# Moving score products ahead of the experts' second products, and pairing those, in a retention and mixture-of-experts layer on eight cores

## The chip, the cores and the metric

The kernel runs on the 8 cores of one Trainium2 chip. Each core has its own two batch rows of the input (2 of 16, 512 tokens of 128 features) and all weights; the cores exchange nothing. The metric is the device time in microseconds of the slowest core; the median of several runs counts.

## What is computed

The reference normalises the input (layer norm over 128 features), and adds two branches to it. One is a retention (attention without softmax, 16 heads of 8 features, with a fixed decay by distance, group norm over each head and an output projection). The other is a mixture of 8 experts that is applied in two loops, each with its own RMS norm and its own routing.

```python
x = L0_attn_x                                   # 16 x 256 x 128
xn = _layernorm(x, axis=-1)
x = x + _L0_attn_ref(xn, ...) + _L0_ffn_ref(xn, ...)

# _L0_attn_ref
attn = jnp.einsum('bihd,bjhd->bhij', q, k) * decay[None] / scale
y = jnp.einsum('bhij,bjhd->bihd', attn, v)      # then a group norm per head, then @ W_o.T

# _L0_ffn_ref
for _ in range(LOOPS):                          # 2
    zn = _rmsnorm(z, norm_w)
    x = zn.reshape(T, D)
    combine = _combine_weights(x, w_macro, w_micro)
    h = jax.nn.silu(jnp.einsum('td,efd->tef', x, w1))
    y = jnp.einsum('tef,edf->ted', h, w2)
    mixed = jnp.einsum('ted,te->td', y, combine)
    z = z + mixed.reshape(B, S, D)
```

## The kernel before

Every engine has its own program, written out by hand, and works it off in order; they meet through semaphores. There are two rounds `r`, one for each loop of the mixture, each with 16 steps `s`.

- `up s` (`expert_up`, lines 441 to 443; `half_up` for steps 0 and 1): one half of one expert's first product, three products of 512 columns into one of two banks. ScalarE applies silu to it (`hidden`, line 666) and frees the bank. An `up` waits until the bank of two steps ago has been read.
- `down e` (`expert_down`, with `down_tile` in lines 469 and 471): the second product of expert `e`, four token tiles with two products each, into bank `down[e % 2]`; each of these is two entries in the trace, so an expert has eight pairs of entries. VectorE multiplies each tile by its routing weight and adds it (`weigh`, line 797, one instruction a tile). Experts 0 to 5 are done in the steps that `PE_AT["down"]` names. Experts 6 and 7 are done in `ending`, in two halves of two tiles each, partly in banks of others: tiles 2 and 3 of expert 6 go into `score[0]`.
- The retention of the two batch rows `b` is spread over the steps. In round one: projections in steps 2 and 3, keys and values in 4 and 5, and `state b` (line 528) in steps 6 and 7. `state b` needs `k0` of VectorE (`ret_k0`, line 905, in VectorE's steps 4 and 5) and copies of ScalarE.
- The scores: sixteen `score` products (line 543), of 512 columns each, eight for each batch row, into two banks in turn. VectorE multiplies each with the decay (`ret_mask`, line 919, here mask n for score n), which frees the bank: score n waits for mask n-2. Numbered through, scores 0 to 7 belong to batch row 0, 8 to 15 to row 1. Scores 8 and 9 run at the start of round two, 10 and 11 in its step 4, 12 and 13 in step 7, 14 and 15 in step 8.
- `ret_av` (line 557) multiplies the masked scores by the values: for batch row 0 between the rounds, for row 1 in step 10 of round two. `ret_head_mean` (line 569) and `ret_out` (line 574) end a batch row.
- Between the rounds the chain is: last `weigh` of round one, square sum (line 774), GpSimd's power (line 997), normalising (line 780), transposes on TensorE (line 411), copies of ScalarE and VectorE, first `up` of round two.
- The router of each round is a chain of 24 small operations on VectorE (lines 828 to 891), each waiting for the one before it, in VectorE's steps 0 to 3.

TensorE's `others(r, s)`, behind each `up s`, does what is due in this step, in a fixed order: logits, down, project, keys and values, state, score, values, head mean, output. VectorE's `others` has an order of its own: router, weight parts, weigh, parts, `k0`, state, masks, moments, attention. The tables at the top of the file say what is due when:

```python
"state": ((0, 6), (0, 7)),
"down": ((0, 6), (0, 7), (0, 9), (0, 10), (0, 13), (0, 14),
         (1, 7), (1, 8), (1, 10), (1, 11), (1, 13), (1, 15)),
"score": ((0, 12), (0, 12), (0, 13), (0, 13), (0, 14), (0, 14), (0, 15), (0, 15),
          (0, K + 1), (0, K + 1), (1, 4), (1, 4), (1, 7), (1, 7), (1, 8), (1, 8)),
```

Of the kernel before, what the change touches and what calls it, by code (L numbers as in the profile page):

```python
# [29 lines left out]
TB = T // P  # L30
# [3 lines left out]
G = H // GH  # L34
# [8 lines left out]
K = E * FC  # L43
# [20 lines left out]
PE_AT = {  # L64
    "logits": ((0, 0), (0, 0), (1, 0), (1, 0)),
    "project": ((0, 2), (0, 3)),
    "keys_values": ((0, 4), (0, 5)),
    "state": ((0, 6), (0, 7)),
    "down": ((0, 6), (0, 7), (0, 9), (0, 10), (0, 13), (0, 14),
             (1, 7), (1, 8), (1, 10), (1, 11), (1, 13), (1, 15)),  # L70
    "score": ((0, 12), (0, 12), (0, 13), (0, 13), (0, 14), (0, 14), (0, 15), (0, 15),
              (0, K + 1), (0, K + 1), (1, 4), (1, 4), (1, 7), (1, 7), (1, 8), (1, 8)),
    "values": ((0, K), (0, K), (1, 10), (1, 10)),
    "head_mean": ((1, 3), (1, 12)),
# [27 lines left out]
def due(steps, now):  # L102

    return [n for n, at in enumerate(steps) if at == now]
# [56 lines left out]
def wait(eng, sem, value):  # L161

    if value > 0:
        eng.wait_ge(sem, value)
# [3 lines left out]
ENDING = ((LAST - 1, 0), (LAST - 1, 1), (LAST, 0), (LAST, 1), (LAST - 1, 2), (LAST - 1, 3), (LAST, 2), (LAST, 3))  # L168
# [10 lines left out]
def acc_of(r, e, t):  # L179
    if e < WHOLE:  # L180
        return (r * E + e) * TI + t + 1
    return (r * E + WHOLE) * TI + ENDING.index((e, t)) + 1
# [7 lines left out]
def program(nc, x, head, w_proj, w1, w2, tail, decay, out):  # L190
    qk_dram = nc.dram_tensor("query_key_parts", (BC, 2, GH, DH, COPIES, G, T), F32, kind="Internal").ap()

    with ExitStack() as ctx:
# [3 lines left out]
        def bank(name):  # L197
            return ctx.enter_context(nc.psum_tensor(name, [P, 512], F32))
# [7 lines left out]
        def head_of(name):  # L206
            return hd[:, HEAD[name][0]:HEAD[name][1]]
# [5 lines left out]
        half = head_of("minus_half")  # L213
# [53 lines left out]
        down = [bank(f"down{n}") for n in range(2)]  # L267
        score = [bank(f"score{n}") for n in range(2)]
# [135 lines left out]
        def _(pe):  # L404
# [15 lines left out]
            def logits(r, n):  # L420

                if r == 0 and n == 0:
                    pe.wait_ge(s_router_hi, 1)
                    pe.wait_ge(s_router_lo, 1)
                pe.wait_ge(s_zlo, BC * r + n + 1)
                for t in range(n * TB, (n + 1) * TB):
                    toks = slice(t * P, (t + 1) * P)
                    pe.matmul(mix[:, t * P:t * P + 2 * NR], zhi[:, toks], router_w[:],
                              start=True, stop=False, skip_group_check=True)
                    mm = pe.matmul(mix[:, t * P:t * P + NR], zlo[:, toks], router_w[:, 0:NR],  # L430
                                   start=False, stop=True, skip_group_check=True)
                mm.then_inc(s_logit, 1)
# [41 lines left out]
            def expert_down(r, e):  # L474
# [8 lines left out]
                    mm = down_tile(down[e % 2], e, t)  # L483
                mm.then_inc(s_down, 1)

            def ending(r, half):
                tiles = range(half * TB, (half + 1) * TB)
                if half == 0:
                    if r == 0:
                        pe.wait_ge(s_w2[NW - 1], 16)  # L490
                    pe.wait_ge(s_h, r * K + FC * LAST)
                    pe.wait_ge(s_acc, acc_of(r, WHOLE - 2, TI - 1))
                else:

                    pe.wait_ge(s_A, TB * G * (r + 1) - 1)
                for t in tiles:
                    mm = down_tile(ending_bank[LAST - 1, half], LAST - 1, t)
                mm.then_inc(s_down, 1)
                if half == 0:
                    pe.wait_ge(s_h, (r + 1) * K)  # L500
                else:
                    pe.wait_ge(s_acc, acc_of(r, WHOLE - 1, TI - 1))
                for t in tiles:
                    if t == TI - 1:
                        pe.wait_ge(s_acc, acc_of(r, LAST - 1, TB - 1))
                    down_tile(ending_bank[LAST, t], LAST, t).then_inc(s_down, 1)
# [24 lines left out]
            def ret_score(b, n):  # L531
                g, t = n // TB, n % TB
                toks = slice(t * P, (t + 1) * P)
                if n == 0:
                    pe.wait_ge(s_stack[b], 16 * (GH + 1))
                    if b == 0:
                        pe.wait_ge(s_parts_lo, 2)
                        pe.wait_ge(s_q1, BC)
                    else:

                        pe.wait_ge(s_acc, acc_of(0, LAST - 1, TI - 1))
                wait(pe, s_A, b * TB * G + n - 1)
                pe.matmul(score[n % 2][:, :], kstack[:, b, g, toks], qblk[:, :, b, g, toks], start=True, stop=True)\  # L543
                    .then_inc(s_score, 1)
# [33 lines left out]
            def others(r, s):  # L578
                for n in due(PE_AT["logits"], (r, s)):
                    logits(*divmod(n, BC))  # L580
                for n in due(PE_AT["down"], (r, s)):
                    expert_down(*divmod(n, WHOLE))
                for m in due(PE_AT["project"], (r, s)):
                    ret_proj(m)
                for b in due(PE_AT["keys_values"], (r, s)):
                    ret_kv(b)
                for b in due(PE_AT["state"], (r, s)):
                    ret_state(b)
                for n in due(PE_AT["score"], (r, s)):
                    ret_score(*divmod(n, TB * G))  # L590
                for n in due(PE_AT["values"], (r, s)):
                    if n % TB > 0:
                        ret_earlier(n // TB)
                    ret_av(*divmod(n, TB))
                for b in due(PE_AT["head_mean"], (r, s)):
                    ret_head_mean(b)
                for b in due(PE_AT["output"], (r, s)):
                    ret_out(b)
# [137 lines left out]
        def _(dve):  # L736
# [21 lines left out]
            def weights_low(g):  # L758
                dve.wait_ge(s_w1hi[g], 1)
                cols = slice(g * WG, (g + 1) * WG)  # L760
                dve.tensor_tensor(w1lo[:, cols, :], w1nat[:, cols, :], w1hi[:, cols, :].bitcast(F32), ALU.subtract)\
                    .then_inc(s_w1lo[g], 1)
# [149 lines left out]
            def ret_mask(b, n):  # L912
                g, t = n // TB, n % TB
                dve.wait_ge(s_score, b * TB * G + n + 1)
                if b == 0 and n == 0:
                    dve.wait_ge(s_decay, 16)
                if b > 0 and n < TB:
                    dve.wait_ge(s_av, TB * (b - 1) + t + 1)
                dve.tensor_tensor(A[:, t, g].rearrange("p h q -> p (h q)"), score[n % 2][:, :],  # L919
                                  decay_sb[:, g, :], ALU.mult).then_inc(s_A, 1)  # L920
# [6 lines left out]
            def ret_add(b, e):  # L927
# [4 lines left out]
                dve.tensor_tensor(total[:, tiles, :], mix[:, 0:T].rearrange("p (t d) -> p t d", t=TB),  # L932
                                  total[:, tiles, :], ALU.add).then_inc(s_attn, 1)

            def others(r, s):
                if r == 1 and s == 0:
                    logits_sum(r)
                for part in due(DVE_AT["router"][r], s):
                    router(r, part)
                for g in due(DVE_AT["w1_low"], (r, s)):  # L940
                    weights_low(g)
                for n in due(PE_AT["down"], (r, s)):
                    for t in range(TI):
                        weigh(*divmod(n, WHOLE), t)
                for m in due(DVE_AT["parts"], (r, s)):
                    ret_parts_low(m)
                for b in due(DVE_AT["keys"], (r, s)):
                    ret_k0(b)
                for b in due(DVE_AT["state"], (r, s)):
                    ret_state(b)  # L950
                for n in due(PE_AT["score"], (r, s)):
                    ret_mask(*divmod(n, TB * G))
                for b in due(DVE_AT["moments"], (r, s)):
                    ret_stats(b)
                for b in due(DVE_AT["attention"], (r, s)):
                    ret_add(b, last_before((r, s)))
# [17 lines left out]
            for r in range(ROUNDS):  # L974
                for s in range(K):
                    others(r, s)
                for e, t in ENDING[:4]:
                    weigh(r, e, t)
                if r == 0:
                    square_sum(0)  # L980
                for e, t in ENDING[4:]:
                    weigh(r, e, t)
                if r == 0:
                    square_sum(1)
                    for n, _, tiles in halves():
                        normalise(n, tiles)
                    for n, cols, _ in halves():
                        norm_low(1, n, cols)
                    others(r, K + 1)
# [118 lines left out]
```

## Time and profile before

| | |
|---|---|
| median of 3 runs | 86.59 us (86.58 to 86.60) |
| profiled execution | 86.86 us, span of its slowest core 85.3 us |
| spans of the eight cores | 84.0 to 85.3 us |
| busy: TensorE, weight loads, VectorE, ScalarE, GpSimd | 93%, 80%, 62%, 37%, 18% |
| shape that takes most of TensorE | down products, 2 x 112 entries of 275 ns |

Times in the trace are microseconds from the start of the span, on core 0, the slowest. "PE" is TensorE, "PEld" its weight loads, "DVE" VectorE, "ACT" ScalarE, "POOL" GpSimd; L469 is line 469 of the kernel. A product is pipelined: the next one starts before the record of this one ends, so what a product costs is read from start to start. The ends of products are modelled. In a line of the timeline the second number is the time from the start of the first to the end of the last instruction of the line, and "x4" says how many these are; what stands in brackets is the idle time of the engine ahead of it and what ended it.

### The profile page before, as it was taken

The numbers are of one execution on the slowest core, as the hardware profiler recorded it, in microseconds if no ns is written. First come the engines' busy times: TensorE is split into PE (matmuls) and PEld (weight loads), VectorE is DVE, ScalarE is ACT, GpSimd is POOL, SyncE is SP. The second block draws the span as 40 slices with busy tenths as digits, with TensorE's granted clock in tenths as the row PEclk, the third lists the DMA queues.
The fourth block names the chain that finished last, engine by engine and source line by source line (L and its number), as shares of the span: only waits on it lengthen the run. The fifth ranks groups of instructions, "written<-read, shape, count | busy, mean of one in ns | idle before, by whom it ended". The sixth has DMA issues, their size and how long they took to land.

```text
span 85.3 us, 2060 instructions; the slowest of 8 cores (84.0 to 85.3 us)
## 1 busy us (share of the span) xinstructions
PE 79.0 (93%) x606; PEld 68.3 (80%) x606; DVE 52.9 (62%) x183; ACT 31.9 (37%) x67; POOL 15.4 (18%) x38
## 2 busy tenths in 40 slices
PE   2999998999999999996899999999999999999970
PEld 2999695478998998993698759769898889989960
DVE  2948876797836437387978438876769420440890
ACT  2951437979225116122011225866205002525000
POOL 5955600000000000000004203266000004340000
PEclk9999999999999999999999999999999999999999
DMA  0699999605366891840000000000000000000012
GB/s 0 107 314 281 285 369 278 253 0 177 117 207 109 217 289 30 209 138 4 0 0 0 8 0 0 0 0 0 0 0 12 0 0 0 0 12 0 0 55 68
DMA packets 4538, 7.55 MB, mean 88 GB/s; under 512 B 560, under 2 KB 2736, under 8 KB 4400
## 3 DMA queue, kind: packets, MB, share of 16 engines
q1 hardware_dynamic: 4384, 7.34, 28.8%
q10 hardware_dynamic: 144, 0.09, 1.1%
q8 instruction: 5, 0.08, 0.4%
q14 instruction: 5, 0.04, 0.2%
HBM read 5.59 MB, written 1.84 MB: 87 GB/s over the span
## 4 chain that ended last, share of the span: by engine, by line
PE 88%; DVE 4%; issue 3%; ACT 1%; DVEq 0%; ACTq 0%
PE down L469 14%; PE down L471 14%; PE up L602 8%; PE up L441 8%; PE up L443 7%; PE up L442 7%; PE yy L557 5%; PE score L543 5%; PE score L513 2%; DVE total L797 2%; PE up L457 2%; PE up L463 2%; PE up L460 1%; PE mix L411 1%; PE up L471 1%
## 5 line engine op out<-in xcount | busy, mean ns | idle before, releaser
L666 ACT ACTIVATE hf<-up 128x512 f32<-128x512 f32 x32 | 19.0, 600 | 31.6 <-PE up L443 28.4
L469 PE MATMUL down<-w2nat,hf 128*128 128x128 f32 x112 | 21.7, 275 | 0.0
L471 PE MATMUL down<-w2nat,hf 128*128 128x128 f32 x112 | 21.7, 275 | 0.0
L469 PEld LDWEIGHTS down<-w2nat,hf 128*128 128x128 f32 x112 | 17.9, 191 | 1.2 <-issue 0.2
L471 PEld LDWEIGHTS down<-w2nat,hf 128*128 128x128 f32 x112 | 17.0, 192 | 0.0
L797 DVE SCALAR_TENSOR_TENSOR total<-down,combine_tok,total 128x128 f32<-128x128 f32 x28 | 8.1, 344 | 9.8 <-PE down L471 9.5
L441 PE MATMUL up<-zhi,w1hi 128*128 128x512 f32 x28 | 12.8, 456 | 0.3
L797 DVE SCALAR_TENSOR_TENSOR z_more<-down,combine_tok,z_more 128x128 f32<-128x128 f32 x28 | 8.2, 345 | 7.7 <-PE down L471 7.6
L443 PE MATMUL up<-zlo,w1hi 128*128 128x512 f32 x28 | 11.0, 394 | 0.0
L442 PE MATMUL up<-zhi,w1lo 128*128 128x512 f32 x28 | 11.0, 394 | 0.0
L919 DVE TENSOR_TENSOR A<-score,decay_sb 128x512 f32<-128x512 f32 x16 | 10.3, 682 | 0.6 <-PE score L543 0.5
L602 PE MATMUL up<-zeros 128*128 128x256 f32 x34 | 6.8, 389 | 1.6 <-DVE zeros L959 1.6
L997 POOL TENSOR_TENSOR rstd<-ms,hd 128x2 f32<-128x2 f32 x2 | 1.5, 752 | 36.2 <-DVE squares_dve L774 36.2
L602 PEld LDWEIGHTS up<-zeros 128*128 128x128 f32 x34 | 6.7, 301 | 1.6 <-issue 1.6
L441 PEld LDWEIGHTS up<-zhi,w1hi 128*128 128x128 f32 x28 | 5.3, 190 | 2.5 <-issue 1.9
L543 PE MATMUL score<-qblk,kstack 96*128 96x512 f32 x16 | 5.7, 429 | 1.2 <-DVE A L919 1.1
L443 PEld LDWEIGHTS up<-zlo,w1hi 128*128 128x128 f32 x28 | 5.3, 188 | 1.2
L442 PEld LDWEIGHTS up<-zhi,w1lo 128*128 128x128 f32 x28 | 5.3, 191 | 0.6 <-issue 0.2
L543 PEld LDWEIGHTS score<-qblk,kstack 96*128 96x128 f32 x16 | 2.7, 189 | 2.2 <-issue 2.1
L557 PE MATMUL yy<-A,vpad 128*32 128x128 f32 x128 | 4.3, 276 | 0.0
L557 PEld LDWEIGHTS yy<-A,vpad 128*32 128x32 f32 x128 | 3.3, 109 | 0.5
L1046 POOL MEMSET qblk<- 96x4096 f32 x1 | 3.5, 3508 | 0.4 <-POOLq L1063 0.4
(141 smaller groups left out, 105.0 us busy)
## 6 DMA issues: line engine op xcount, KB each, us to landing
query_key_parts<-parts SPq DMA_DIRECT2D x12, 128.0 KB, 2.4
w1nat<-w SPq DMA_DIRECT2D x4, 256.0 KB, 5.8
w2nat<-w SPq DMA_DIRECT2D x4, 256.0 KB, 8.0
decay_sb<-decay SPq DMA_DIRECT2D x1, 1024.0 KB, 10.3
qblk<-query_key_parts SPq DMA_DIRECT2D x8, 96.0 KB
kstack<-query_key_parts SPq DMA_DIRECT2D x2, 384.0 KB
xin<-x SPq DMA_DIRECT2D x1, 256.0 KB, 4.8
wproj<-w_proj SPq DMA_DIRECT2D x1, 256.0 KB, 6.2
```

The source lines that it names most:

```text
L441: pe.matmul(o, w1hi[:, k, :], zhi[:], start=True, stop=False)
L442: pe.matmul(o, w1lo[:, k, :], zhi[:], start=False, stop=False)
L443: pe.matmul(o, w1hi[:, k, :], zlo[:], start=False, stop=True).then_inc(s_up, 1)
L469: pe.matmul(o[:, toks], hf[:, FC * e, toks], w2nat[:, FC * e, :], start=True, stop=False, skip_group_check=True)
L471: return pe.matmul(o[:, toks], hf[:, FC * e + 1, toks], w2nat[:, FC * e + 1, :], start=False, stop=True, skip_group_check=True)
L543: pe.matmul(score[n % 2][:, :], kstack[:, b, g, toks], qblk[:, :, b, g, toks], start=True, stop=True)\
L557: mm = pe.matmul(yy[32 * g:32 * g + 32, t * P:(t + 1) * P], vpad[:, b, t, g, h, :, :].rearrange("p a d -> p (a d)"), A[:, t, g, h, :], sta ...
L602: pe.matmul(up[0][:, 0:T], zeros[:, 0:P], zeros[:], start=True, stop=True)
L666: act.activation(hf[:, k, :], up[n % 2][:, :], ACT.Silu).then_inc(s_h, 1)
L797: dve.scalar_tensor_tensor(out=dst, in0=src, scalar=combine[:, e // PG, e % PG, t:t + 1], in1=dst, op0=ALU.mult, op1=ALU.add).then_inc(s_a ...
L919: dve.tensor_tensor(A[:, t, g].rearrange("p h q -> p (h q)"), score[n % 2][:, :], decay_sb[:, g, :], ALU.mult).then_inc(s_A, 1)
L1046: pool.memset(qblk[:, 0:2].rearrange("p h b g n -> p (h b g n)").bitcast(F32), 0.0)
```

## The change

Four things change. The steps in which the down products are due move, so that two experts share a step: 0 and 1 in step 7, 2 and 3 in step 10 of round one, 4 and 5 in steps 12 and 13; in round two steps 8, 11 and 14. In round one the scores of a step stand ahead of its down products, on TensorE, and the masks ahead of the weighs, on VectorE. The fourth pair of scores, 6 and 7, moves from step 15 into the first half of the ending, between the tiles of expert 6 and those of expert 7; their masks move between the weighs of these. In round two the order within a step stays.

```diff
-    "down": ((0, 6), (0, 7), (0, 9), (0, 10), (0, 13), (0, 14),
-             (1, 7), (1, 8), (1, 10), (1, 11), (1, 13), (1, 15)),
-    "score": ((0, 12), (0, 12), (0, 13), (0, 13), (0, 14), (0, 14), (0, 15), (0, 15),
+    "down": ((0, 7), (0, 7), (0, 10), (0, 10), (0, 12), (0, 13),
+             (1, 8), (1, 8), (1, 11), (1, 11), (1, 14), (1, 14)),
+    "score": ((0, 12), (0, 12), (0, 13), (0, 13), (0, 14), (0, 14), (0, K), (0, K),
               (0, K + 1), (0, K + 1), (1, 4), (1, 4), (1, 7), (1, 7), (1, 8), (1, 8)),
@@ TensorE
+            def scores(r, s):
+                for n in due(PE_AT["score"], (r, s)):
+                    ret_score(*divmod(n, TB * G))
+
             def ending(r, half):
...
                     mm = down_tile(ending_bank[LAST - 1, half], LAST - 1, t)
                 mm.then_inc(s_down, 1)
+                if half == 0:
+                    scores(r, K)
                 if half == 0:
                     pe.wait_ge(s_h, (r + 1) * K)
...
             def others(r, s):
                 for n in due(PE_AT["logits"], (r, s)):
                     logits(*divmod(n, BC))
+                if r == 0:
+                    scores(r, s)
                 for n in due(PE_AT["down"], (r, s)):
                     expert_down(*divmod(n, WHOLE))
...
-                for n in due(PE_AT["score"], (r, s)):
-                    ret_score(*divmod(n, TB * G))
+                if r > 0:
+                    scores(r, s)
@@ VectorE
+            def masks(r, s):
+                for n in due(PE_AT["score"], (r, s)):
+                    ret_mask(*divmod(n, TB * G))
+
             def others(r, s):
...
+                if r == 0 and s < K:
+                    masks(r, s)
                 for n in due(PE_AT["down"], (r, s)):
                     for t in range(TI):
                         weigh(*divmod(n, WHOLE), t)
...
-                for n in due(PE_AT["score"], (r, s)):
-                    ret_mask(*divmod(n, TB * G))
+                if r > 0 or s > K:
+                    masks(r, s)
...
-                for e, t in ENDING[:4]:
+                for e, t in ENDING[:2]:
+                    weigh(r, e, t)
+                masks(r, K)
+                for e, t in ENDING[2:4]:
                     weigh(r, e, t)
```

## Rows read from the trace of the kernel before

**Rows 1.** The page: span, busy time by engine, VectorE's weighs (busy, mean ns).

```profile
span 85.3 us, 2060 instructions; the slowest of 8 cores (84.0 to 85.3 us)
PE 79.0 (93%) x606; PEld 68.3 (80%) x606; DVE 52.9 (62%) x183; ACT 31.9 (37%) x67; POOL 15.4 (18%) x38
...
L797 DVE SCALAR_TENSOR_TENSOR z_more<-down,combine_tok,z_more 128x128 f32<-128x128 f32 x28 | 8.2, 345 | 7.7 <-PE down L471 7.6
```

**Rows 2.** Waits of TensorE: who for whom, total us, times, longest.

```profile
PE score L543 <- DVE A L919: 1.1, 1, 1.1
```

**Rows 3.** Timeline of TensorE, down 5 to the ending: start, us, what.

```profile
38.18 0.39 PE L471 MATMUL down<-w2nat,hf 128*128 128x128 f32 x2
...
39.34 0.40 PE L443 MATMUL up<-zlo,w1hi 128*128 128x512 f32 x1
40.82 1.06 PE L543 MATMUL score<-qblk,kstack 96*128 96x512 f32 x2 [1.07 <-DVE A L919]
41.75 0.46 PE L469 MATMUL down<-w2nat,hf 128*128 128x128 f32 x2
...
45.18 0.39 PE L471 MATMUL down<-w2nat,hf 128*128 128x128 f32 x2
```

**Rows 4.** Timeline of TensorE, `up 5` to down 0 of round two.

```profile
55.99 0.39 PE L443 MATMUL up<-zlo,w1hi 128*128 128x512 f32 x1
56.22 0.40 PE L441 MATMUL up<-zhi,w1hi 128*128 128x512 f32 x1
...
57.22 0.47 PE L441 MATMUL up<-zhi,w1hi 128*128 128x512 f32 x1
...
58.00 0.38 PE L469 MATMUL down<-w2nat,hf 128*128 128x128 f32 x2
```

**Rows 5.** Timeline of TensorE, from down 2 to `up 10` of round one.

```profile
26.86 0.38 PE L469 MATMUL down<-w2nat,hf 128*128 128x128 f32 x2
...
28.56 0.48 PE L441 MATMUL up<-zhi,w1hi 128*128 128x512 f32 x1
28.87 0.39 PE L442 MATMUL up<-zhi,w1lo 128*128 128x512 f32 x1
```

**Rows 6.** Timeline of VectorE, weigh of expert 5 to the ending.

```profile
38.74 1.33 DVE L797 SCALAR_TENSOR_TENSOR z_more<-down,combine_tok,z_more 128x128 f32<-128x128 f32 x4 [0.63 <-PE down L471]
39.99 2.69 DVE L919 TENSOR_TENSOR A<-score,decay_sb 128x512 f32<-128x512 f32 x4
43.06 0.61 DVE L797 SCALAR_TENSOR_TENSOR z_more<-down,combine_tok,z_more 128x128 f32<-128x128 f32 x2 [0.38 <-PE down L471]
```

**Rows 7.** The chain that ended last, between mask 4 and score 6.

```profile
40.68 0.14 issue
```

**Rows 8.** Windows: stretch, its length, busy us by engine, granted clock, DMA.

```profile
38.88:41.75 2.87, 1.67 (x6) 0.78 (x5) 2.64 (x7) 0.60 (x1) 0.00 (x0) 1.00 0.01 3
...
57.22:69.36 12.14, 12.14 (x135) 10.80 (x135) 7.82 (x22) 3.61 (x6) 1.56 (x3) 1.00 0.01 2
69.36:82.54 13.18, 13.18 (x105) 12.50 (x101) 5.93 (x21) 3.58 (x7) 2.79 (x13) 1.00 0.01 2
```

**Rows 9.** Timeline of VectorE, round two: sum of the logits, masks 10 and 11.

```profile
52.68 0.26 DVE L803 TENSOR_REDUCE logit<-mix 128x48 f32<-128x96 f32 x1 [0.23 <-PE mix L430]
...
57.78 1.29 DVE L919 TENSOR_TENSOR A<-score,decay_sb 128x512 f32<-128x512 f32 x2
```

**Rows 10.** Timeline of TensorE, steps 6 and 7 of round one.

```profile
20.75 0.38 PE L469 MATMUL down<-w2nat,hf 128*128 128x128 f32 x2
...
22.53 0.39 PE L528 MATMUL yy<-v,k 128*128 128x128 f32 x2
```

**Rows 11.** Timeline of VectorE, steps 3 and 4 of round one: `k0`.

```profile
20.85 0.69 DVE L761 TENSOR_TENSOR w1lo<-w1nat,w1hi 128x512 fp32r<-128x512 f32 x1
21.46 0.28 DVE L905 TENSOR_TENSOR k<-yy,tl 128x128 f32<-128x128 f32 x1
```

**Rows 12.** Timeline of ScalarE, behind `up 5` and `up 6` of round two.

```profile
56.48 1.30 ACT L666 ACTIVATE hf<-up 128x512 f32<-128x512 f32 x2 [0.56 <-PE up L443]
```

## The prediction

> **What bounds the kernel now.** I read the page first: TensorE is busy for 79.0 of the 85.3 us of the span, VectorE for 62%, the others for less [rows 1]. So the question is where TensorE waits, before and after. The list of waits names one wait of size for TensorE inside the work: a score product waits for a mask of VectorE [rows 2]. The timeline shows where: `up 15` of round one starts its last product at 39.34, score 6 comes only at 40.82 [rows 3]. From the shapes I take the unit costs: a product of 512 columns takes 0.23 us from start to start (55.99 to 56.22 [rows 4]), so an up product of three takes 0.70, and the two scores of a step, of 512 columns too, 0.46. The eight product pairs of one expert's down product run from 26.86 to 28.87 less one up product of 0.23 [rows 5]: 1.78, or 0.223 a pair.
>
> With these the wait can be weighed whole. After 39.57 TensorE has two scores (0.46) and the 16 pairs of the ending (3.57) to do, which would end at 43.60; the last pair starts at 45.18 and ends at 45.40 [rows 3]. So 1.80 us are lost, more than the 1.1 us in the list, since score 7 waits as well. The reason stands in VectorE's rows: `weigh` of expert 5 holds VectorE to 39.99, then masks 4 to 7 run in one go [rows 6]. Score 6 needs mask 4, score 7 mask 5. From the end of a mask to the score that it releases the chain shows 0.14 [rows 7]; from the end of the down product (38.18 plus 0.22) to the first weigh (38.74) it is 0.34 [rows 3, 6].
>
> The second round has no wait on TensorE from 57.22 on: its busy time equals the stretch in both windows [rows 8]. What is taken from it there or put ahead of it shows in the end, us for us.
>
> **The change, part by part.**
>
> *Scores ahead, the fourth pair inside the ending.* I count from the end of `up 15` as zero. Down 5 now ends 1.86 earlier (`up 14`, scores 4 and 5, `up 15`: 0.70 + 0.46 + 0.70), its weigh starts at -1.52 and takes four steps of 0.26 (two weighs take 0.61, one 0.35 [rows 1, 6]), to -0.48. Masks start 0.61 apart and take 0.68 (two take 1.29 [rows 9]): mask 4 ends at 0.20, mask 5 at 0.81. TensorE does tiles 0 and 1 of expert 6 up to 0.89; score 6 could start at 0.34, score 7 at 0.95, and they come at 0.89 and 1.12: no wait. Tiles 0 and 1 of expert 7 end at 2.24. On VectorE the two weighs of expert 6 start at 0.89 + 0.34 = 1.23, mask 6 at 1.75, ending at 2.43. Behind it waits the second half of the ending, which writes into the bank that mask 6 reads: it can start at 2.57, so 0.33 are lost. Bounds 0.19 (without the 0.14) and 0.45. So of the 1.80 (bounds 1.70 to 1.81) 0.33 comes back here. Mask 7 and the weighs of expert 7, first half, push VectorE's last weigh of the round from 4.69 (4.35 + 0.34) to about 4.77, and this weigh leads over the square sum and GpSimd to round two. Cost 0.08, bounds 0 and 0.15.
>
> *Expert products in twos, round one.* Down 0 leaves step 6. Its cover was for `state 0`: this needs `k0` of batch row 0 from VectorE. Before, TensorE was in down 0 from 20.75 to 22.53 [rows 10] and found `k0` ready; VectorE starts it at 21.46, behind a weight part, and takes 0.28 [rows 11]. Now `state 0` stands right behind `up 6`, at 20.75, while `k0` ends at 21.74; with the 0.14 of the chain it starts at 21.88. That is a wait of 1.13, bounds 0.99 (no latency) and 1.25 (a weight load of the fresh `k0` behind the wait). Behind it in TensorE's queue stand `up 7` and all the rest, and nothing later in the round was waiting for something that does not move along: the next wait was that at score 6, which VectorE's answer to TensorE's own down 5 sets.
>
> Next, `up 8`, `up 9` and `up 10` now follow one another. An up product waits for ScalarE to have emptied its bank two products ago. Three in a row stand in round two: `up 5` starts its last product at 55.99, ends at 56.22, and `up 7` starts at 57.22 [rows 4], with ScalarE's two activations starting at 56.48 [rows 12]. So `up n+2` starts no earlier than 1.00 after the end of `up n`, of which `up n+1` fills 0.70: 0.30 lost. I put this down for `up 10` (bounds 0.25, 0.35). The other runs of ups in round one are pairs. Down 2 and 3, and 0 and 1, use both banks, so no bank is waited for in a pair.
>
> Round one so far: -1.80 + 0.33 + 0.08 + 1.13 + 0.30 = +0.04.
>
> *Expert products in twos, round two.* Step 7 loses down 0, from 58.00 [rows 4], and scores 12 and 13 move up to 58.00. Score 12 needs the mask of score 10, score 13 that of 11. VectorE does these at 57.78, in one go of 1.29, right behind the router's chain of small operations that begins at 52.68 [rows 9] and that nothing in the change touches; both sides hang on the same logits, so the distance holds even if the round starts later. Mask 10 ends at 58.46, score 12 starts at 58.60; mask 11 ends at 59.07, score 13 starts at 59.21 and ends at 59.44. Unhindered the two would end at 58.46. Cost 0.98, bounds 0.84 (without the latency) and 1.05. Before, down 0 hid all of it. Behind score 12 in TensorE's queue stand `up 8` and downs 0 and 1; ScalarE and VectorE's weighs follow those, and no one gains time by it.
>
> Further on: in step 12 to 14 `up 12`, `head_mean` (0.23) and two ups are in a row, so `up 14` waits 1.00 - 0.93 = 0.07 (bounds 0, 0.10). In step 10 the values product now follows `up 10` and needs mask 14, which on VectorE stands behind the weigh of expert 1. From the end of down 1, mask 14 is seen at 0.34 + 4 x 0.26 + 0.68 + 0.14 = 2.20, and TensorE comes at 0.46 (scores) + 0.45 (output product: two pairs) + 1.40 (two ups) = 2.31: nothing, 0.05 at most. At the end of the round all masks are done, and the last weigh follows TensorE's last pair as before.
>
> Down products grouped in twos save nothing by themselves. The first up product behind a down product takes 0.31 (28.56 to 28.87) in place of 0.23 [rows 5], but its start is recorded as much early: eight pairs from 26.86 are 1.78 to the point where the 0.23 begins.
>
> **Sum.** +0.04 + 0.98 + 0.07 = +1.09 us. The profiled execution took 86.86 us, with a span of 85.3; by the sum it becomes 87.95, with a span of 86.4. The median of the runs is 0.27 lower, at 86.59, so the forecast is 87.68. All low bounds (with 1.81 saved) give +0.46, 87.05; all high ones (1.70 saved) +1.70, 88.29.
>
> **The rivals.**
> - *Faster: VectorE is ahead of TensorE at both new waits.* Then -1.13 and -0.98: 85.57. It decides from `k0` ending by 20.61 and mask 10 starting by about 57.2. Against it: VectorE starts them at 21.46 and 57.78 [rows 9, 11], in chains that have no step behind a down product, so no moved piece can bring them forward. For it: only that VectorE has no down product to weigh so early. Chance 0.04.
> - *Only one of the two waits binds.* One of them is absorbed by a wait that I don't see. Without the first 86.55, without the second 86.70: no change that can be measured. TensorE's rows show no such wait. 0.06.
> - *The wait at the ending stays.* Masks 6 and 7 now stand ahead of four weighs; if the weigh of expert 5 comes late again by a mask or two (0.61 each), 0.6 to 1.2 of the gain is lost: 88.3 to 88.9. For it: VectorE is busy for 2.64 of the 2.87 us around 40 [rows 8]. Against it: by the count above score 6 has 0.55 to spare and score 7 0.17. 0.07.
> - *TensorE's clock falls in a new wait.* In the window with the wait of before the granted clock is 1.00, that is 2.4 GHz, with TensorE busy 1.67 of 2.87 us [rows 8]; the new waits are shorter. Were downs 0 and 1, 16 pairs or 3.57 us behind the first new wait, to run at 1.2 GHz, they would take twice as long: 91.25. The Trainium skill, "TensorE: Matmul & The Clock Gate", Part 1, What's actually happening, says that the engine is throttled by default and only activity lifts that, which would speak against a change that puts waits between products; by that rule the time would be the 91.25, and the trace does not bear it out for a wait of this length. 0.02.
>
> **How the numbers follow.** The forecast has 0.81: 87.68 us, with its own range of 87.05 to 88.29. The rivals hold 0.19, so I leave them out of the range. A measurement of this kernel tells about 0.2% (0.17 us) from no change: faster 0.04; the same 0.06, of the second rival; slower 0.90, forecast and the last two rivals.
>
> **What would show it.** In the trace of the changed kernel: `state 0` of round one starts about 1.1 us behind the end of `up 6`, just behind `k0`; `up 10` stands 0.3 late; scores 6 and 7 come with no wait and 0.3 is lost ahead of the second half of the ending; round two starts within 0.2 us of where it did; scores 12 and 13 lie 0.6 apart behind masks 10 and 11; from there on the profile is the same, 1 us later. I am wrong if `k0` or mask 10 stand earlier against TensorE than above, or if scores 4 to 7 wait again.

## The result and the profile after

| | before | after |
|---|---|---|
| median | 86.59 us (86.58 to 86.90, 4 runs) | 88.09 us (87.95 to 88.22, 4 runs) |
| profiled execution, its span | 86.86, 85.3 us | 87.95, 86.4 us |

The ratio is 1.0153, with a 95% interval of 1.0121 to 1.0185: the change makes the kernel slower by 1.50 us, where 1.09 were forecast. The time lies in the range.

The page of the changed kernel, span and busy time by engine: the answer to [rows 1]. The amount of work is the same; TensorE's share falls because it waits more.

```profile
span 86.4 us, 2060 instructions; the slowest of 8 cores (85.8 to 86.4 us)
PE 79.1 (92%) x606; PEld 67.9 (79%) x606; DVE 52.9 (61%) x183; ACT 32.1 (37%) x67; POOL 15.4 (18%) x38
```

The waits of the changed kernel (who for whom, total us, times, longest). In place of the one line of [rows 2] stand two; TensorE's lines are shifted by 6, VectorE's by 8, so L534 is the state product and L549 the score.

```profile
PE yy L534 <- DVE k L913: 1.2, 1, 1.2
...
PE score L549 <- DVE A L927: 0.4, 1, 0.4
```

The timeline of the changed kernel on core 4, now the slowest (its rows start 0.73 us earlier than those of before, on core 0: `up 6` ends at 20.02 in place of 20.75). In order: `state 0` with `k0`; `up 10`; the ending, with the weigh of expert 5, masks 4 and 5, and masks 6 and 7; scores 12 and 13 with masks 10 to 13; the values product with the weigh of expert 1 and mask 14; `up 14`.

```profile
19.79 0.39 PE L443 MATMUL up<-zlo,w1hi 128*128 128x512 f32 x1
21.41 0.46 PE L534 MATMUL yy<-v,k 128*128 128x128 f32 x2 [1.23 <-DVE k L913]
21.62 0.48 PE L441 MATMUL up<-zhi,w1hi 128*128 128x512 f32 x1
...
20.70 0.28 DVE L913 TENSOR_TENSOR k<-yy,tl 128x128 f32<-128x128 f32 x1
...
27.35 0.40 PE L443 MATMUL up<-zlo,w1hi 128*128 128x512 f32 x1
27.89 0.47 PE L441 MATMUL up<-zhi,w1hi 128*128 128x512 f32 x1
28.20 0.39 PE L442 MATMUL up<-zhi,w1lo 128*128 128x512 f32 x1
...
41.49 0.82 PE L549 MATMUL score<-qblk,kstack 96*128 96x512 f32 x2
42.15 0.38 PE L469 MATMUL up<-w2nat,hf 128*128 128x128 f32 x2
...
43.26 0.46 PE L469 MATMUL score<-w2nat,hf 128*128 128x128 f32 x2
...
44.90 0.39 PE L471 MATMUL down<-w2nat,hf 128*128 128x128 f32 x2
...
39.16 1.34 DVE L805 SCALAR_TENSOR_TENSOR z_more<-down,combine_tok,z_more 128x128 f32<-128x128 f32 x4 [0.64 <-PE down L471]
40.41 1.28 DVE L927 TENSOR_TENSOR A<-score,decay_sb 128x512 f32<-128x512 f32 x2
...
42.44 1.28 DVE L927 TENSOR_TENSOR A<-score,decay_sb 128x512 f32<-128x512 f32 x2
...
57.48 0.40 PE L443 MATMUL up<-zlo,w1hi 128*128 128x512 f32 x1
58.33 1.07 PE L549 MATMUL score<-qblk,kstack 96*128 96x512 f32 x2 [0.45 <-DVE A L927]
59.23 0.40 PE L441 MATMUL up<-zhi,w1hi 128*128 128x512 f32 x1
...
57.49 2.70 DVE L927 TENSOR_TENSOR A<-score,decay_sb 128x512 f32<-128x512 f32 x4
...
65.58 0.39 PE L443 MATMUL up<-zlo,w1hi 128*128 128x512 f32 x1
65.99 1.08 PE L563 MATMUL yy<-A,vpad 128*32 128x128 f32 x32
...
63.85 0.35 DVE L805 SCALAR_TENSOR_TENSOR total<-down,combine_tok,total 128x128 f32<-128x128 f32 x1 [0.58 <-PE down L471]
64.38 0.87 DVE L805 SCALAR_TENSOR_TENSOR total<-down,combine_tok,total 128x128 f32<-128x128 f32 x3 [0.17 <-DVE total L805]
65.16 1.28 DVE L927 TENSOR_TENSOR A<-score,decay_sb 128x512 f32<-128x512 f32 x2
...
74.17 0.40 PE L443 MATMUL up<-zlo,w1hi 128*128 128x512 f32 x1
74.49 0.47 PE L441 MATMUL up<-zhi,w1hi 128*128 128x512 f32 x1
74.80 0.39 PE L442 MATMUL up<-zhi,w1lo 128*128 128x512 f32 x1
```

What to see: `up 6` ends at 20.02, `k0` at 20.98, `state 0` starts only at 21.41, against [rows 10], where it found all ready. Score 6 starts at once behind the tiles of expert 6, where it waited for mask 4 in [rows 3]. The second half of the ending starts at 43.26, 0.14 behind the end of mask 6 (42.44 plus 0.68). Scores 12 and 13 lie 0.6 apart behind masks 10 and 11, where down 0 stood in [rows 4].

The whole path of TensorE, stretch by stretch. The numbers are medians of the eight cores, from one start in the timeline to the next; the end of an up product is the start of its last part plus 0.23. A down product that comes or leaves counts as 1.78.

| stretch | before | after | moved | lost (+) |
|---|---|---|---|---|
| first `up` to end of `up 6` | 10.79 | 10.59 | nothing | -0.20 |
| end of `up 6` to `up 7` | 1.92 | 1.62 | down 0 leaves | +1.48 |
| `up 7` to `up 8` | 2.71 | 4.49 | down 0 comes | 0 |
| `up 8` to end of `up 10` | 3.96 | 2.55 | down 2 leaves | +0.37 |
| to end of `up 12` | 3.18 | 4.96 | down 2 comes | 0 |
| to end of `up 15` | 7.16 | 7.04 | downs 4, 5 and the scores change places | -0.12 |
| to the values product of row 0 | 5.92 | 4.54 | scores 6 and 7 move | -1.38 |
| to end of `up 7`, round two | 12.49 | 12.48 | nothing | -0.01 |
| to `up 8` | 2.26 | 1.53 | down 0 leaves | +1.05 |
| to `up 14` | 15.01 | 15.26 | one comes, one leaves | +0.25 |
| to the last pair | 7.04 | 8.84 | down 4 comes | +0.02 |
| all | 72.40 | 73.96 | | +1.56 |

The first line is no effect of the change: the order is the same there, and single cores take 10.55 or 10.8 in both kernels. The medians of the stretches add up to 1.46, not to the 1.56 of the last line, as the median of a sum is not the sum of the medians. From the end of `up 6` on, where the change begins, the median core takes 61.65 before and 63.29 after: 1.64 more.

### The profile page after: what moved, and what is told of

The parts are those of the page before. It is cut to its first block, busy times and chain, and to the rows that moved or that the text cites. A ratio compares the mean times of both kernels' runs of the same rounds, so it can differ in the third digit from the quotient of the medians.

```text
span 86.4 us, 2060 instructions; the slowest of 8 cores (85.8 to 86.4 us)
## 1 busy us (share of the span) xinstructions
PE 79.1 (92%) x606; PEld 67.9 (79%) x606; DVE 52.9 (61%) x183; ACT 32.1 (37%) x67; POOL 15.4 (18%) x38
## 4 chain that ended last, share of the span: by engine, by line
PE 79%; DVE 7%; issue 5%; ACT 4%; DVEq 0%; ACTq 0%
PE down L471 14%; PE down L469 14%; PE up L610 8%; PE up L441 6%; PE up L443 5%; PE up L442 5%; PE yy L563 5%; PE score L549 4%; PE score L519 2%; PE up L457 2%; PE up L463 2%; ACT hf L674 1%; PE score L469 1%; DVE total L805 1%; PE up L460 1%
## 5 line engine op out<-in xcount | busy, mean ns | idle before, releaser
L549 PE MATMUL score<-qblk,kstack 96*128 96x512 f32 x16 | 5.7, 423 | 0.6 <-DVE A L927 0.4
L549 PEld LDWEIGHTS score<-qblk,kstack 96*128 96x128 f32 x16 | 2.9, 189 | 1.9 <-issue 1.4
```

## The experiments

**Each cover given back, one at a time.** The state products behind downs 0 and 1:

```diff
-    "state": ((0, 6), (0, 7)),     # TensorE's table, and VectorE's
+    "state": ((0, 7), (0, 7)),
```

> Undoes one move of the changed kernel: both state products stand behind downs 0 and 1 in step 7. The theory (the new wait for k0 is on the path, its whole cost is lost): the profile of the changed kernel has 1.62 us from the end of up 6 to up 7, where state 0 alone needs 0.14, so 1.48 us are gained: 88.09 becomes 86.6. A rival: on other cores than the slowest of before the score products of step 12 wait for the loads of queries and keys, up to 0.45 us in the trace of before; if this wait comes back, the gain is 1.0 to 1.4: 86.7 to 87.1. A second rival, that the wait only moves to another consumer of VectorE: no gain, 88.1.

Measured: 87.04 us, ratio to before 1.0024 (0.9990 to 1.0057), against 1.0153 of the changed kernel. In the trace `up 7` starts right behind `up 6`, and the wait for `k0` is gone. By the ratios of the two runs of the changed kernel (the second stands below) 1.1 to 1.25 us come back; the intervals do not tell this from 1.48. By the trace 1.42 come back on the median core, from the end of `up 6` to the last pair. But the slowest core of the profiled execution, core 2, waits elsewhere now (waits of this kernel):

```profile
PE score L549 <- DMA kstack<-query_key_parts: 0.9, 1, 0.9
```

There the stretch from `up 12` to `up 15` takes 8.23 us, on the other cores 7.06 to 7.18. So the first rival has its part, on this core. A core that comes earlier to step 12 can find the loads of queries and keys not yet landed, and the wait at `state 0` had hidden this. The other traces bear it out: in the five profiled executions that keep a wait at `state 0` (the changed kernel twice, and three of the edits below) no core of 40 takes more than 7.07 from `up 12` to `up 15`; in the five without it whose scores have no other wait there (before, this one, and three edits below) 18 of 40 take 7.10 to 8.24.

Round two as before:

```diff
-             (1, 8), (1, 8), (1, 11), (1, 11), (1, 14), (1, 14)),
+             (1, 7), (1, 8), (1, 10), (1, 11), (1, 13), (1, 15)),
```

> The down products of round two stand in the steps of the kernel before; round one is that of the changed kernel. Theory (scores 12 and 13 lost their cover): 1.07 us between up 7 and up 8 and 0.25 us further on come back, 88.09 becomes 86.8. Rival (round two lost by something that its start brings along, as a late VectorE): the wait for mask 10 stays behind down 0 and less than 0.5 us is gained, 87.6 or more.

Measured: 87.02 us, ratio 1.0013 (0.9985 to 1.0041), 1.4% or 1.2 us below the changed kernel. In the trace every stretch of round two is that of before again (2.26, 15.01, 7.05), and first `up` to last pair is 1.34 less than with the change. The rival falls.

To set these two beside the changed kernel, that was run once more:

> The changed kernel once more, with nothing edited, so that the kernels with one cover back can be set against it beside the same runs of before: ratio 1.013 to 1.015.

Measured: 88.41 us, ratio 1.0169 (1.0100 to 1.0237), a little above what was expected, which lies in the interval.

**Why the wait at `state 0` was 0.35 larger than worked out.** The product has two waits in a row, for `k0` and then for ScalarE's copies. The edit turns them round:

```diff
-                pe.wait_ge(s_k0, b + 1)
                 pe.wait_ge(s_v, V_COPIES * (b + 1))
+                pe.wait_ge(s_k0, b + 1)
```

> The changed kernel with the two waits of the state product in the other order: first ScalarE's copies, which are done long before, then VectorE's k0. From the end of k0 to the weight load of state 0 the changed kernel takes 0.40 us, where a score product takes 0.11 from the end of its mask. Theory 1 (a wait that is passed ahead of a further wait costs some 0.3): the load comes 0.1 to 0.15 us behind k0 and 0.28 us are gained, 87.8. Theory 2 (it is the load of a freshly written k0 in full precision): 0.40 stays, 88.09.

Measured, first the changed kernel's weight load of `state 0` (timeline of the loads), behind a `k0` that ends at 20.98:

```profile
21.38 0.30 PEld L534 LDWEIGHTS yy<-v,k 128*128 128x128 f32 x2 [1.63 <-issue]
```

Then the kernel with the waits turned round: VectorE's `k0` and the load.

```profile
21.06 0.28 DVE L913 TENSOR_TENSOR k<-yy,tl 128x128 f32<-128x128 f32 x1
...
21.46 0.30 PEld L534 LDWEIGHTS yy<-v,k 128*128 128x128 f32 x2 [1.35 <-issue]
```

From the end of `k0` to the load it is 0.40 with `k0` awaited first, 0.12 with `k0` awaited last, on all eight cores, and the stretch from `up 6` to `up 7` falls from 1.62 to 1.34 on all cores. Theory 1 holds in the trace. The time, 88.09 us and 1.0131 (1.0093 to 1.0170), can't tell 0.28 us from the changed kernel.

Whether it is `k0` alone for which TensorE waits:

```diff
-    "w1_low": (None, (0, 1), (0, 3), (0, 5)),     # VectorE's table
+    "w1_low": (None, (0, 1), (0, 5), (0, 5)),
```

> The changed kernel with one weight part of VectorE (the low half of the third group, 0.61 us from its start to the next) behind k0 of the first batch row in place of ahead of it. Theory (TensorE waits at state 0 for this k0 alone): k0 and state 0 come 0.6 us earlier against up 6, the wait falls from 1.48 to 0.87, 87.5. Rival (the wait is on ScalarE's copies or on the products ahead): state 0 stays where it is, 88.09.

Measured: the stretch from `up 6` to `up 7` falls from 1.62 to 1.02; 87.67 us, ratio 1.0075 (1.0048 to 1.0103). `k0` moved by a weight part, and `state 0` with it. The rival falls.

**What the rest of the change is worth.** Both covers given back together:

```diff
-    "state": ((0, 6), (0, 7)),     # both tables
+    "state": ((0, 7), (0, 7)),
-             (1, 8), (1, 8), (1, 11), (1, 11), (1, 14), (1, 14)),
+             (1, 7), (1, 8), (1, 10), (1, 11), (1, 13), (1, 15)),
```

> State products behind downs 0 and 1, and round two as before: of the change, the scores ahead, the fourth pair in the ending and the pairs of down products in round one stay. Theory (two covers taken away cost all that was lost, and the rest of the change is a gain): the end of up 15 to the values products takes 4.54 us in place of 5.92, up 10 costs 0.38; that is 1.0 us below the kernel before, ratio 0.988. The wait for the loads of queries and keys, which both have on some cores, stays as it is. Rival (the gain at the ending is given back in round two): ratio 1.00.

Measured: 85.56 us, ratio 0.9828 (0.9790 to 0.9865), and 71.31 from first `up` to last pair, 1.09 less than before. So the rest of the change is a gain that round two does not give back. The path agrees with the 1.0 us expected; the ratio shows some 0.5% more, for which these runs name no cause.

All down products where they were before; scores ahead and the fourth pair in the ending stay:

```diff
-    "down": ((0, 7), (0, 7), (0, 10), (0, 10), (0, 12), (0, 13),
-             (1, 8), (1, 8), (1, 11), (1, 11), (1, 14), (1, 14)),
+    "down": ((0, 6), (0, 7), (0, 9), (0, 10), (0, 13), (0, 14),
+             (1, 7), (1, 8), (1, 10), (1, 11), (1, 13), (1, 15)),
```

> The down products stand in the steps of the kernel before in both rounds; only the scores ahead and the fourth pair in the ending stay. Theory: the pairs bring nothing, and without them the 0.38 at up 10 and the 0.11 at score 7 go too: 1.5 us below the kernel before, ratio 0.983, and below the kernel with both moves undone by 0.4 to 0.5. Rival (pairs save changes between the two kinds of products, 0.08 each): not better than that kernel.

Measured: 86.05 us, ratio 0.9908 (0.9869 to 0.9948); the expectation missed, and for neither reason that it named. (It is not better than the kernel with both covers back, as the rival said, but a wait makes it so, not the pairs.) The stretch from `up 12` to `up 15` takes 7.88 in place of 7.06. Timeline of this kernel, core 4:

```profile
31.91 0.62 PE L549 MATMUL score<-qblk,kstack 96*128 96x512 f32 x2
...
32.83 0.39 PE L443 MATMUL up<-zlo,w1hi 128*128 128x512 f32 x1
33.31 1.06 PE L549 MATMUL score<-qblk,kstack 96*128 96x512 f32 x2
34.28 0.46 PE L469 MATMUL down<-w2nat,hf 128*128 128x128 f32 x2
...
32.48 2.71 DVE L927 TENSOR_TENSOR A<-score,decay_sb 128x512 f32<-128x512 f32 x4 [0.49 <-PE score L549]
```

Between scores 1 and 2 there is one up product only (0.70), and masks 0 to 3 run in one go: scores 2 and 3 wait for masks 0 and 1. In the change down 4 in step 12 covers just this. The scores ahead and the earlier steps of downs 4 and 5 belong together.

On top of that kernel, the masks of the ending first:

```diff
-                for e, t in ENDING[:2]:
-                    weigh(r, e, t)
                 masks(r, K)
-                for e, t in ENDING[2:4]:
+                for e, t in ENDING[:4]:
                     weigh(r, e, t)
```

> As the kernel with the scores ahead and the fourth pair alone, but masks 6 and 7 stand ahead of the weighs of expert 6 in the ending. Theory (the second half of the ending waits for mask 6, which these two weighs push back): the wait of 0.3 ahead of it goes, 1.75 us below the kernel before, ratio 0.980. Rival (the two weighs, now later, hold something else up, as the bank of expert 6 for the last tile): no gain over the kernel without this edit, ratio 0.983.

Measured: 85.96 us, ratio 0.9869 (0.9825 to 0.9912), not told apart from the kernel without the edit. The trace shows both sides: from `up 15` to the values product 4.19 in place of 4.54, but from there to round two 3.26 in place of 2.86. The 0.35 are given back at the transposes (timeline of this kernel, core 5):

```profile
45.07 0.49 PE L554 MATMUL yy<-q,state 128*128 128x128 f32 x2
45.87 0.50 PE L411 MATMUL mix<-hd,zn 128*128 128x128 f32 x2 [0.32 <-DVE zn L788]
```

The chain from the last weigh over square sum and normalising is what counts there, not TensorE. So the 0.3 ahead of the second half of the ending cost nothing that this edit could win.

The order alone, with the fourth pair left in step 15:

```diff
-    "score": (..., (0, 14), (0, 14), (0, K), (0, K),
+    "score": (..., (0, 14), (0, 14), (0, 15), (0, 15),
```

> Only the order within a step of round one: scores ahead of the down product, masks ahead of the weighs; the fourth pair stays in step 15 and all down products stay where they were. Theory (the wait of 1.80 comes from masks 4 and 5 behind the weigh of expert 5, nothing else): score 6 and 7 come with no wait, mask 6 ends well ahead of the second half of the ending; the whole 1.80 is gained, ratio 0.979, and the fourth pair need not move. Rival (masks 6 and 7 stand behind the weigh of expert 5, so a wait of 0.6 to 1.2 stays ahead of the second half): ratio 0.987 to 0.993.

Measured: 86.29 us, ratio 0.9887 (0.9727 to 1.0047): by time this settles nothing. By the trace scores 6 and 7 come with no wait (timeline, core 7):

```profile
40.21 0.39 PE L443 MATMUL up<-zlo,w1hi 128*128 128x512 f32 x1
40.44 0.63 PE L549 MATMUL score<-qblk,kstack 96*128 96x512 f32 x2
40.91 0.39 PE L469 MATMUL down<-w2nat,hf 128*128 128x128 f32 x2
...
42.70 0.39 PE L469 MATMUL score<-w2nat,hf 128*128 128x128 f32 x2
```

The stretch to the values product is 4.14, so the whole 1.78 of its wait is gone, and 0.08 come back up to round two (2.94). From `up 12` to `up 15` it has the 7.88 of the kernel with the scores alone. So the theory holds for these two scores, and the rival's wait ahead of the second half does not come. With down 5 in step 14, then, the pair need not move; with down 5 in step 13 that was not tried.

**The best order.** Scores ahead, fourth pair in the ending, downs 4 and 5 in steps 12 and 13, all other down products as before:

```diff
-    "down": ((0, 7), (0, 7), (0, 10), (0, 10), (0, 12), (0, 13),
-             (1, 8), (1, 8), (1, 11), (1, 11), (1, 14), (1, 14)),
+    "down": ((0, 6), (0, 7), (0, 9), (0, 10), (0, 12), (0, 13),
+             (1, 7), (1, 8), (1, 10), (1, 11), (1, 13), (1, 15)),
```

> Scores ahead, the fourth pair in the ending, and downs 4 and 5 in steps 12 and 13, where each stands as the cover between two steps' scores; downs 0 to 3 one a step as before (6, 7, 9, 10), round two as before. Theory (the 0.82 us that the kernel with the scores alone lost between up 12 and up 15 is a wait of scores 2 and 3 for masks 0 and 1, which down 4 in step 12 covers; pairing 0 to 3 costs only the wait at up 10): up 12 to up 15 takes 7.06 again, up 8 to up 10 loses 0.38; 0.38 below the kernel with both covers back, ratio 0.979; where the loads of queries and keys set step 12, part of the 0.38 is given back, ratio 0.983. Rival (it is the pairs that save time): above that kernel, ratio 0.985 or more.

Measured: 85.39 us, ratio 0.9838 (0.9783 to 0.9893). `up 12` to `up 15` takes 7.07 to 7.35 and `up 8` to `up 10` no wait; from first `up` to last pair it is 71.00, 0.31 less than with the pairs of round one, where 0.38 were expected. The time does not tell the two apart.

And with down 0 of round two between `up 6` and `up 7`:

```diff
-             (1, 7), (1, 8), (1, 10), (1, 11), (1, 13), (1, 15)),
+             (1, 6), (1, 8), (1, 10), (1, 11), (1, 13), (1, 15)),
```

> As the kernel with one down product a step, and in round two down 0 stands in step 6, between up 6 and up 7, one step earlier. Theory (in a run of three up products the third waits 0.38 for ScalarE, whatever the round): the stretch from up 2 to the end of up 7, 5.55 us, grows by 1.40 in place of 1.78, the scores 12 and 13 come with no wait behind up 7, and 0.38 us are gained: ratio 0.975 to 0.979. Rival (VectorE's weigh of expert 0 stands ahead of masks 12 and 13 and holds up scores 14 and 15): no gain, ratio 0.979 to 0.983.

Measured: 85.21 us, ratio 0.9809 (0.9753 to 0.9865), the lowest median of all. `up 2` to the end of `up 7` grows by 1.42 only, and the scores behind `up 7` need 0.47 (timeline, core 7):

```profile
55.70 0.38 PE L469 MATMUL down<-w2nat,hf 128*128 128x128 f32 x2
...
57.95 0.39 PE L443 MATMUL up<-zlo,w1hi 128*128 128x512 f32 x1
58.18 0.63 PE L549 MATMUL score<-qblk,kstack 96*128 96x512 f32 x2
```

First `up` to last pair is 70.56, 0.44 less. From `up 8` to `up 14` it takes 14.99, where the kernel before has 15.01, so scores 14 and 15 are not held up as the rival said. By the trace the theory holds; the ratio alone would fit the rival (0.979 to 0.983), and its interval overlaps that of the kernel with down 0 in step 7. This kernel is faster than both the kernel before and the changed one.

## Why the prediction was right, and where it was not

- *The wait at scores 6 and 7 goes, part of it comes back ahead of the second half of the ending.* Forecast -1.80 + 0.33 = -1.47 up to the values product, measured -1.38; forecast 0.08 on the way to round two, measured nothing (2.86 in both). The sums, -1.39 and -1.38, agree because these two errors cancel, which is luck. The first error is a wait of score 7 that was not foreseen: the two scores and their way to the next tile take 0.66 (41.49 to 42.15) in place of 0.55. The step that failed is "takes four steps of 0.26": the weigh of expert 5 holds VectorE for 1.25, not 1.04 (39.16 to 40.41; in [rows 6] already 38.74 to 39.99). So mask 5 ends at 41.69, 1.01 behind the end of `up 15` in place of 0.81. Why these four weighs take longer than others stays open.
- *`state 0` loses its cover.* Right in place and cause, wrong in size: 1.13 forecast, with a bound of 1.25, 1.48 measured. The step that failed is "with the 0.14 of the chain it starts at 21.88": it took the latency of a score, which has one wait, for a product with two in a row. Turned round, the wait is 1.20; the 0.07 that are left have the size of the early start in the next point.
- *`up 10` waits for ScalarE.* 0.30 forecast, 0.37 measured. The start that a row shows behind a wait is 0.08 early, as it is behind a down product: 27.89 to 28.20 is 0.31. I knew that of down products and did not carry it over to waits; the same 0.08 is missing at `up 14` and in the next point.
- *Scores 12 and 13 lose their cover.* 0.98 forecast, 1.05 measured.
- *`up 14` and the values product.* 0.07 forecast with 0.05 at most for the second, 0.25 measured: 74.40 to 74.49 and the 0.08 of the early start at `up 14`, and 0.08 more than before ahead of the values product. The count for mask 14 has the same four steps of 0.26; the weigh of expert 1 takes 1.31 (63.85 to 65.16), mask 14 ends at 65.84, and the product starts at 65.99.
- *"Nothing later in the round was waiting for something that does not move along".* True of core 0, whose rows I read, and wrong for others: between `up 12` and `up 15` the cores of before take 7.06 to 7.51, and with the change 7.01 to 7.07. On core 4 of the kernel before, the slowest there in this stretch, score 0 comes 0.37 behind the end of `up 12` (30.89 plus 0.23):

```profile
30.89 0.40 PE L443 MATMUL up<-zlo,w1hi 128*128 128x512 f32 x1
31.49 0.70 PE L543 MATMUL score<-qblk,kstack 96*128 96x512 f32 x2 [0.20 <-issue]
```

  The profile names no releaser there; where `state 0` was moved behind downs 0 and 1, it names the load of the keys in the same place. The wait at `state 0` covers this: -0.12 in the median. It is the second rival in a small part.
- *Pairs save nothing by themselves.* In round one, pairs of downs 0 to 3 cost 0.31 by the trace; round two's pairs only cost.
- *No fall of TensorE's clock.* The granted clock of the eight cores is 0.997 to 1.000 after, 0.997 to 1.000 before; in the stretches of the two new waits on core 4 (20.02 to 21.41 and 57.71 to 59.94) it is 1.00.

The errors add up to 0.35 + 0.07 + 0.07 + 0.18 - 0.12 = 0.55 too little on the path. That is what the trace has from the end of `up 6` to the last pair: 1.64 more than before, where 1.09 were forecast. The medians of the runs differ by 0.41 more than forecast. Three terms lie outside their own bounds (1.48, 0.37 and 0.25), and the total is still in the range, near its upper end, because other terms had room. That the profiled execution shows just the 87.95 us and the span of 86.4 that the sum names is luck too: its slowest core comes to the end of `up 6` 0.73 us earlier than the core of before that was read.

## What to carry to other kernels

A product that is moved leaves behind all the waits that it covered, each of them, on whatever engine: list them before it moves (here down 0 covered `k0` in one round and two masks in the other). What covers what belongs together: the scores ahead, with the fourth pair in the ending, were worth 1.6% to 1.7% by the medians with a down product between two steps' scores, and 0.9% without. Read the waits on all cores, not on the slowest alone, as the next one behind a wait that goes may stand on another core.

## What the hardware showed that was not expected

Of two waits in a row ahead of this TensorE product, the order counts when the late one stands first. From the end of VectorE's write to the weight load that waits for it: 0.40 us where a second, long fulfilled wait stood behind the late one (20.98 to 21.38; 0.40 again where `k0` came a weight part earlier), 0.12 with the late one last (21.34 to 21.46). The second wait was for ScalarE's copies, which end 2.1 us before `k0`. The Trainium skill, "Perfetto Trace Analysis", Identifying Dependency Chains, says that an instruction that waits for several engines may get semaphore instructions of its own put ahead of it. The trace of the changed kernel agrees: ahead of the load, at 21.4, it has one for each of the two waits (core 4; the first start of each belongs to `state 0`).

```profile
L532 PEldq EVENT_SEMAPHORE  x2: 51/51/51, 21.0 to 24.0; - x2
...
L533 PEldq EVENT_SEMAPHORE  x2: 51/51/51, 21.3 to 24.1; - x2
```

The one for `k0` starts right behind its end (20.98), and the one for the copies 0.28 later. With the order turned round only one of them is left behind `k0`. The price of the order was 0.28 us here; it was measured at this one product only.
